# Cross-attention and quantised FFN on eight cores: the w3 load behind c's last reader, group 1's products issued by half, and 256-column filling products in the tail

## The chip, the cores and the metric

The kernel runs on all 8 cores of one Trainium2 chip. Each core works on its own 4 of the 32 sequences; nothing is exchanged. The metric is the device time of the slowest core in microseconds (us), lower is better. A profiled execution also gives each core's span, from its first to its last instruction.

## The reference

For each sequence x (64 channels x 512 positions) and a context c of the same shape:

```
x = x + xattn(layernorm(x), c)        # linear attention, 8 heads of 64
x = x + ffn(layernorm(x))

xattn(q, ctx):
    q, k, v = Wq q, Wk ctx, Wv ctx                 # 512 x 512, split into 8 heads
    q = softmax over a head's 64 channels / 8;  k = softmax over the 512 positions
    context = k v^T;  out = context^T q;  out = Wo out + bo
    return out / |out|_channels * g * 8            # norm over the 64 channels

ffn(x):
    h = layernorm(x) * gamma + beta
    h = fq(h) fq(w1)^T + b1;  h = gelu(h)
    return fq(h) fq(w3)^T + b3
fq(x) = round(x / s) * s, s = max|row| / 127       # int8 fake quantisation by row
```

## The kernel before, in words

A core has NB = 4 sequences (b = 0 to 3). The attention runs sequence by sequence, the FFN on two groups g of two sequences (128 rows each). All five engines run instruction lists that are written out by hand; waits are on semaphores, so each engine's order is the order of the calls at the end of its function, and an engine that waits holds all that is behind it.

**Attention.** `guard(b, n)` (TensorE, L1074) makes coarse logits in bank A, `maximum(b, n)` (VectorE, L750 and L752) takes their maxima, `k_row` and `q_rows` turn these into rows (TensorE L1083, L1090; the copy on ScalarE L475, L479). `logits(b, n)` (TensorE, L1112 to L1116) makes the exact logits less the maximum, `exp` (ScalarE, L486) exponentiates, `kv` and `m_rows` (TensorE, L1129, L1141) form the context with Wv and Wo folded in, `m_sums` and `m_normalise` (VectorE) scale it, `attend(b, j)` (TensorE, L1159) applies it to a quarter of the positions, `head_sums` and `divide` (VectorE, L777, L784) divide by the softmax sums, `halve` (GpSimd) or `heads_last` (VectorE) adds up the heads, and `normalise` (L831) applies the norm.

**FFN.** `residual_transpose(g)` (TensorE, L1197) turns the attention result, `ffn(g, ...)` on VectorE is a chain of steps named in FFN_V: x1 (residual, L848), nm, x1g, z (layernorm), amax1, s1, inv1 (scale), round1, tr_0 (half of the transposed rows, L873), u (scaled product, L893), then after gelu on ScalarE the same again: top, s2, inv2, round2, tr_1, f. Group 1 does u and f in halves of 256 columns (u_0, u_1, f_0, f_1). On TensorE each product is three calls: `ffn_transpose` (L1220), `ffn_bias` (bias or residual through a diagonal matrix, L1238) and `ffn_matmul` (L1254). The weights w1 and w3 are quantised on the core: `weight_max` (VectorE, L809), `weight_rows` (GpSimd, L342), `weight_transposes` (TensorE, L1173), `weight_copy` (ScalarE), and the rows of scales by `weight_scales`, `weight_inverses`. w3 is loaded into the memory of the context rows `c_rows`.

**Filling products.** `keep_warm(stage, n)` (TensorE, L1266) issues n products of a zero tile over 512 columns whose result nobody reads: in stage "start" into bank G, in stages "head" and "tail" into bank U. TensorE takes its list in order, so a real product waits for the filling ones ahead of it.

**Loads.** SyncE issues 17 loads in a row, the last w1 (L249). Then it waits until all readers of `c_rows` are done and issues w3, the two residual tiles xr and the FFN rows (L255 to L258), and at the end the three stores of the output.

Of the kernel before, what the change touches and what calls it, by code (L numbers as in the profile page):

```python
# [18 lines left out]
F32 = mybir.dt.float32  # L19
# [4 lines left out]
ALU = mybir.AluOpType  # L24
# [4 lines left out]
P = 128  # L29
# [11 lines left out]
WARM_MATMULS = 11  # L41
# [12 lines left out]
    "warm", "magic", "neg_magic", "identb", "wk_lo0", "q_sel", "g8", "ident16",  # L54
# [24 lines left out]
def build(nc, x2, c2, ctxT, xg, wq2, wk2, wv, woT, bo, g2, rowsB, w1, w3, out):  # L79
# [14 lines left out]
    with ExitStack() as es:  # L94
# [131 lines left out]
        def _(sp):  # L226
# [22 lines left out]
            sp.dma_start(fw_raw[0][:, :, :], w1).then_inc(w_in[0], 16)  # L249
            sp.wait_ge(c_lo0_v, 1)  # L250
# [16 lines left out]
        def _(pool):  # L267
# [93 lines left out]

            memset("ones_c0", cA[0][C:KK, :].bitcast(F32), 1.0)
            memset("ident", ident[:, :], 0.0)
            memset("M0", Mblk[0][:, :, :], 0.0)
            memset("nmk0", nmk[:, :, :, :], 0.0)
            memset("nmq0", nmq[:, :, :, :], 0.0)
            affine("ident1", ident, ALU.not_equal, 1.0, 0, [-1, P], 1)
            memset("ones_c3", cA[3][C:KK, :].bitcast(F32), 1.0)
            memset("hsel", hsel[:, :], 1.0)
            memset("ones_c2", cA[2][C:KK, :].bitcast(F32), 1.0)  # L370
            memset("M1", Mblk[1][:, :, :], 0.0)
            wk_lo1()
            memset("ones_c1", cA[1][C:KK, :].bitcast(F32), 1.0)
            wq_lo()
            affine("hsel1", hsel, ALU.is_ge, 0.0, C * GUARD, [1, HID], -C)
            memset("A1", Aext[C:KK, :, C:C + 1], 1.0)
            memset("A0", Aext[0:C, :, C:C + 1], 0.0)
            memset("M0a", Mblk[0][0:C, :, P:P + 1], 1.0)
            memset("M1a", Mblk[1][0:C, :, P:P + 1], 1.0)
            affine("hsel2", hsel, ALU.is_ge, 0.0, C - 1 - C * GUARD, [-1, HID], C)  # L380
            c_lo(1)
            memset("M0b", Mblk[0][C:P, :, P + 1:MW], 1.0)
            memset("A2", Aext[C:KK, 1:H, 0:C], 0.0)
            c_lo(2)
            q_n(1)
            memset("M1b", Mblk[1][C:P, :, P + 1:MW], 1.0)
            q_lo(1)
            q_n(2)
            c_lo(3)
# [4 lines left out]
            halve(0, 0, 3)  # L394
            weight_rows(0, 1)
            q_n(3)
            weight_rows(0, 2)
            weight_rows(0, 3)
# [3 lines left out]
            q_lo(3)  # L402
# [3 lines left out]
            first_bias_scaled()  # L406
            halve(1, 1, 1)
            halve(1, 1, 2)
            halve(1, 1, 3)
            weight_rows(1, 0)  # L410
            weight_rows(1, 1)
            halve(2, 0, 1)
            residual_bias(0)
            weight_rows(1, 2)
            halve(2, 0, 2)
            weight_rows(1, 3)
            halve(2, 0, 3)
# [14 lines left out]
        def _(act):  # L432
# [123 lines left out]
            c_again(0)  # L556
            wk_hi()
            wq_hi()
            c_again(1)
            k_row(0)  # L560
            prep_q(0)
            exp(0, 0)
            exp(0, 1)
            prep_c(1)
            prep_c(2)
            a_copy(0)
            exp(0, 2)
            prep_c(3)
# [907 lines left out]
```

## Time and profile before

| | us |
|---|---|
| median of 3 runs | 96.2 (96.19 to 96.21) |
| the profiled execution | 96.2 |
| its span on the eight cores | 94.3 to 94.5 |
| of it outside the span of the slowest core (core 2) | 1.7 |
| granted TensorE clock, every core | 1.00 |

The profile is of core 2. Its page gives busy time and the state of each engine in 40 slices; the chain of waits follows the work that ended last back through what released it; the timeline lists instructions in order of time, with the idle time ahead of them in square brackets.

### The profile page before, as it was taken

How to read it: one execution, taken by the hardware profiler on the slowest of the kernel's cores; microseconds unless marked ns; L12 is line 12 of the kernel's file. 1: busy time of each engine (PE TensorE's matmuls, PEld its weight loads, DVE VectorE, ACT ScalarE, POOL GpSimd, SP SyncE). 2: the span in 40 equal slices, each digit the busy share in tenths (PEclk: the TensorE clock that was granted, in tenths of full speed). 3: DMA queues.
4: the chain of work that ended last, by engine and by line, in shares of the span. 5: the costliest groups of instructions: out<-in, count | busy, mean ns of one | idle time of the engine just before them, and what ended most of it. 6: DMA issues, size and time to landing. Idle time of an engine off the chain costs nothing.

```text
span 94.5 us, 1735 instructions; the slowest of 8 cores (94.3 to 94.5 us)
## 1 busy us (share of the span) xinstructions
PE 90.9 (96%) x559; PEld 59.6 (63%) x563; DVE 75.1 (79%) x221; ACT 57.3 (61%) x122; POOL 53.0 (56%) x72
## 2 busy tenths in 40 slices
PE   4976999999999999999999999999899999999998
PEld 1322574466854878877678777758897355665562
DVE  1099999989999689996965988789979889935940
ACT  5514399588746965955467785463769965476300
POOL 6899838426000898899675736789788100059100
DMA  0699996000000049993000000000000000000023
GB/s 21 189 170 276 204 327 260 0 0 7 3 0 0 0 121 358 297 243 104 0 0 0 0 7 0 0 0 0 0 0 3 0 7 0 0 0 0 0 111 111
DMA packets 2810, 6.66 MB, mean 71 GB/s; under 512 B 498, under 2 KB 1138, under 8 KB 2418
## 3 DMA queue, kind: packets, MB, share of 16 engines
q1 hardware_dynamic: 2802, 6.56, 24.6%
q8 instruction: 4, 0.07, 0.3%
q14 instruction: 4, 0.03, 0.2%
HBM read 6.04 MB, written 0.52 MB: 69 GB/s over the span
## 4 chain that ended last, share of the span: by engine, by line
PE 89%; POOL 4%; DVE 3%; ACT 1%; issue 1%; POOLq 0%
PE G L1129 15%; PE U L1159 14%; PE U L1266 14%; PE A L1074 8%; PE B L1112 4%; PE B L1115 4%; PE B L1113 4%; PE B L1116 4%; PE G L1141 3%; PE G L1266 3%; PE A L1254 2%; PE A L1238 2%; PE A L1159 2%; PE B L1254 2%; PE B L1238 2%; PE X L1173 1%
## 5 line engine op out<-in xcount | busy, mean ns | idle before, releaser
L1129 PE MATMUL G<-Ek,cT 128*65 128x512 f32 x32 | 16.3, 592 | 0.0
L1159 PEld LDWEIGHTS U<-Mblk,Eq 128*128 128x128 f32 x112 | 14.2, 190 | 2.6 <-issue 1.7
L1159 PE MATMUL U<-Mblk,Eq 128*128 128x130 f32 x112 | 15.2, 278 | 0.3 <-ACT Eq L486 0.3
L1266 PE MATMUL U<-warm 128*128 128x512 bf16 x59 | 15.2, 379 | 0.1
L486 ACT ACTIVATE Ek<-B 128x512 f32<-128x512 f32 x16 | 9.2, 592 | 6.9 <-PE B L1113 6.7
L750 DVE TENSOR_REDUCE nmk<-A 128x1 bf16<-128x512 f32 x16 | 10.8, 678 | 0.7 <-PE A L1074 0.5
L752 DVE TENSOR_REDUCE nmq<-A 128x8 bf16<-128x512 f32 x16 | 10.7, 681 | 0.3 <-PE A L1074 0.2
L486 ACT ACTIVATE Eq<-B 128x512 f32<-128x512 f32 x16 | 9.0, 590 | 3.0 <-PE B L1116 2.7
L1266 PEld LDWEIGHTS U<-warm 128*128 128x128 bf16 x63 | 6.0, 98 | 6.6 <-issue 1.7
L784 DVE TENSOR_TENSOR V<-U,rs 128x512 f32<-128x512 f32 x14 | 9.6, 686 | 0.3
L1074 PE MATMUL A<-cS,wkS 128*128 128x512 f32 x16 | 8.4, 545 | 1.4 <-DVE nmk L750 0.7
L318 POOL TENSOR_TENSOR t<-V 128x512 f32<-128x512 f32 x6 | 8.0, 1335 | 3.0 <-DVE V L784 2.9
L1266 PE MATMUL G<-warm 128*128 128x512 bf16 x24 | 7.8, 469 | 1.3 <-DVE magic L898 1.3
L305 POOL TENSOR_SCALAR qn<-x_rows,ry_p,nmr 64x512 f32<-64x512 f32 x3 | 2.3, 764 | 11.2 <-DVE nmr L742 8.0
L360 POOL TENSOR_TENSOR xr<-xr,Ek 128x512 f32<-128x512 f32 x2 | 2.5, 1274 | 10.2 <-ACT Ek L506 10.2
L1115 PE MATMUL B<-qS,wqS 128*128 128x512 f32 x16 | 8.1, 506 | 0.0
L1112 PE MATMUL B<-wkS,cS 128*128 128x512 f32 x16 | 7.9, 492 | 0.0
L1074 PE MATMUL A<-wqS,qS 128*128 128x512 f32 x16 | 7.5, 473 | 0.0
L777 DVE RECIPROCAL rs<-U 128x8 f32<-128x8 f32 x14 | 2.9, 204 | 5.0 <-PE U L1159 4.8
L1116 PE MATMUL B<-qA,wqA 72*128 72x512 f32 x16 | 6.4, 398 | 0.0
L1113 PE MATMUL B<-wkA,cA 65*128 65x512 f32 x16 | 6.3, 397 | 0.0
L1074 PEld LDWEIGHTS A<-cS,wkS 128*128 128x128 f32 x16 | 3.0, 189 | 4.3 <-DVE nmk L750 1.2
(175 smaller groups left out, 200.3 us busy)
## 6 DMA issues: line engine op xcount, KB each, us to landing
fw_raw<-w SPq DMA_DIRECT2D x1, 1024.0 KB, 7.1
c_rows<-w SPq DMA_DIRECT2D x1, 1024.0 KB, 5.5
ffn_rows<-rowsB SPq DMA_DIRECT2D x1, 1024.0 KB, 9.7
c_rows<-c SPq DMA_DIRECT2D x4, 128.0 KB, 5.4
x_rows<-x SPq DMA_DIRECT2D x4, 128.0 KB, 5.3
xr<-xg SPq DMA_DIRECT2D x2, 256.0 KB, 6.0
cT<-ctxT SPq DMA_DIRECT2D x1, 390.0 KB, 6.2
wk_raw<-wk SPq DMA_DIRECT2D x1, 256.0 KB, 3.0
```

The lines of the kernel that those rows point to most:

```text
L486: act.activation(dst, B[n % 2][:, :], ACT.Exp).then_inc(exp_a, 1)
L750: ins = dve.tensor_reduce(nmk[:, b, n, GUARD:KK], guard_bank(i), AX, ALU.max, negate=True)
L752: ins = dve.tensor_reduce(nmq[:, b, n - 4, GUARD:KQ], guard_bank(i).rearrange("p (h d) -> p h d", h=H), AX, ALU.max, negate=True)
L784: dve.tensor_tensor(V[j // 2][:, j % 2, :, :].rearrange("p (q h) c -> p q h c", q=NP), u_buffer(b, j)[:, :].rearrange("p (q s) -> p q s", ...
L1074: pe.matmul(guard_bank(i), lhsT, rhs, start=True, stop=True).then_inc(guard_t, 1)
L1112: pe.matmul(bank, cS[b][:, cols], wkS[:, :], start=True, stop=False)
L1113: last = pe.matmul(bank, cA[b][:, cols], wkA[b % 2][:, :], start=False, stop=True)
L1115: pe.matmul(bank, wqS[:, cols], qS[b][:, :], start=True, stop=False)
L1116: last = pe.matmul(bank, wqA[:, cols], qA[b][:, :], start=False, stop=True)
L1129: last = pe.matmul(G[0:KK, :], cT[:, b, j, :], Ek[b % 2][:, j, :], start=j == 0, stop=j == NJ - 1)
L1159: last = pe.matmul(bank[:, q * UW:q * UW + MW], Eq[b][:, q, j * P:(j + 1) * P], Mblk[b % 2][:, q, :], start=True, stop=True)
L1266: pe.matmul(bank[:, 0:512], warm[:, 0:P], warm[:, :], start=True, stop=True)
```

## The change

Five edits are in it:

1. SyncE issues xr[0], xr[1] and the FFN rows right behind w1, ahead of the waits on the context's readers; only w3 stays behind those waits. `c_again(3)` and `c_again(2)`, the copies that w3's load waits for, stand elsewhere on ScalarE.
2. `ffn_bias` and `ffn_matmul` take the half as an argument and are called once for each half of group 1.
3. `keep_warm` in stage "tail" issues products of 256 columns. The tail has 60 filling products of 512 columns before and 60 of 256 after; "start" has 24 before and 24 after (10 instead of 11 ahead of the first `guard`), "head" 3 in both.
4. ScalarE's gelu table is loaded behind `weight_copy(0, 1)` in place of behind `weight_copy(1, 1)`.
5. The order of the calls on GpSimd, ScalarE, VectorE and TensorE is another one in most places.

Its core as a diff:

```diff
             sp.dma_start(fw_raw[0][:, :, :], w1).then_inc(w_in[0], 16)
+            sp.dma_start(xr[0][:, :], xg[0]).then_inc(xr_in[0], 16)
+            sp.dma_start(xr[1][:, :], xg[1]).then_inc(xr_in[1], 16)
+            sp.dma_start(ffn_rows[:, :, :], rowsB).then_inc(ffn_in, 16)
             sp.wait_ge(c_lo0_v, 1)
...
             sp.dma_start(fw_raw[1][:, :, :], w3).then_inc(w_in[1], 16)
-            sp.dma_start(xr[0][:, :], xg[0]).then_inc(xr_in[0], 16)
-            sp.dma_start(xr[1][:, :], xg[1]).then_inc(xr_in[1], 16)
-            sp.dma_start(ffn_rows[:, :, :], rowsB).then_inc(ffn_in, 16)
...
-            def ffn_bias(g, i):
+            def ffn_bias(g, i, half):
...
-                for half in range(1 + g):
-                    pe.matmul((B[1], A)[g][:, half * 512:half * 512 + width], diag[2 * g + i],
-                              (b1s, x1b[g][:, :])[i][:, half * width:(half + 1) * width], start=True, stop=False)
+                pe.matmul((B[1], A)[g][:, half * 512:half * 512 + width], diag[2 * g + i],
+                          (b1s, x1b[g][:, :])[i][:, half * width:(half + 1) * width], start=True, stop=False)
...
-                bank = G if stage == "start" else U
+                bank, width = (G, N) if stage == "start" else (U, N if stage == "head" else N // 2)
                 for _ in range(n):
-                    pe.matmul(bank[:, 0:512], warm[:, 0:P], warm[:, :], start=True, stop=True)
+                    pe.matmul(bank[:, 0:width], warm[:, 0:P], warm[:, 0:width], start=True, stop=True)
...
             c_lo0()
-            wk_lo0()
             input_stats(0)
             maximum(0, 0)
...
+            rsqrt("p0", "seed")
+            wk_lo0()
...
             rsqrt("r1", "w")
             ffn(0, "s2")
-            rsqrt("r1", "seed", "s", "q1", "q2", "r", "y")
+            rsqrt("r1", "seed")
             ffn(0, "inv2")
+            rsqrt("r1", "s", "q1", "q2", "r", "y")
             ffn(1, "z", "amax1", "s1", "inv1", "round1_0", "round1_1", "tr_0", "u_0", "u_1", "top_0", "part", "top_1")
-            ffn(1, "s2", "inv2", "round2_0", "round2_1")
+            ffn(1, "s2", "inv2", "round2_0", "round2_1", "tr_1")
             ffn(0, "f")
-            ffn(1, "tr_1", "f_0", "f_1")
+            ffn(1, "f_0", "f_1")
```

**TensorE behind the last attention product, before.** U and L1266 are filling products, B is group 0's bank, X<-ident,Y is group 1's `residual_transpose`.

```order
L1266 MATMUL U<-warm 128x512 x3
L1220 MATMUL B<-ident,z 128x128 x4
L1266 MATMUL U<-warm 128x512 x3
L1238 MATMUL B<-Ek 128x512
L1266 MATMUL U<-warm 128x512 x3
L1254 MATMUL B<-wT,hT 128x512 x4
L1266 MATMUL U<-warm 128x512 x6
L1197 MATMUL X<-ident,Y 128x128 x4
```

The same place after (L1264 fills):

```order
L1264 MATMUL U<-warm 128x256 x6
L1221 MATMUL B<-ident,z 128x128 x4
L1264 MATMUL U<-warm 128x256
L1238 MATMUL B<-Ek 128x512
L1264 MATMUL U<-warm 128x256 x4
L1252 MATMUL B<-wT,hT 128x512 x4
L1264 MATMUL U<-warm 128x256 x4
L1198 MATMUL X<-ident,Y 128x128 x4
```

The real products stand as before; 15 filling products stay 15, at half the columns.

**TensorE at group 1's first product (bank A), before.** G and U<-ident,z are its transposes.

```order
L1266 MATMUL U<-warm 128x512 x6
L1220 MATMUL G<-ident,z 128x128 x2
L1220 MATMUL U<-ident,z 128x128 x2
L1238 MATMUL A<-Ek 128x256 x2
L1266 MATMUL U<-warm 128x512
L1254 MATMUL A<-wT,hT 128x256 x8
L1238 MATMUL B<-xr,Ek 128x512
```

After:

```order
L1264 MATMUL U<-warm 128x256 x6
L1221 MATMUL G<-ident,z 128x128 x2
L1221 MATMUL U<-ident,z 128x128 x2
L1238 MATMUL A<-Ek 128x256 x2
L1252 MATMUL A<-wT,hT 128x256 x8
L1264 MATMUL U<-warm 128x256 x2
L1238 MATMUL B<-xr,Ek 128x512
```

The filling product between group 1's bias and its product is gone (at the second product too), and both bias halves still stand ahead of both product halves.

**GpSimd at the start, before.** VectorE's first copy waits for the AFFINE_SELECT of `ident`, which comes right behind these.

```order
L280 MEMSET cA 1x512
L280 MEMSET ident 128x128
L280 MEMSET Mblk 128x520
L280 MEMSET nmk 128x1040
L280 MEMSET nmq 128x1152
```

After:

```order
L280 MEMSET nmq 128x1152
L280 MEMSET nmk 128x1040
L280 MEMSET Mblk 128x520
L280 MEMSET ident 128x128
L275 ISA
L275 AFFINE_SELECT ident<-ident 128x128
```

The memset of cA has moved from ahead of `ident` to behind it.

## Rows read from the trace of the kernel before

**Rows 1.** The page: span and busy time by engine.

```profile
span 94.5 us, 1735 instructions; the slowest of 8 cores (94.3 to 94.5 us)
...
PE 90.9 (96%) x559; PEld 59.6 (63%) x563; DVE 75.1 (79%) x221; ACT 57.3 (61%) x122; POOL 53.0 (56%) x72
```

**Rows 2.** Chain of waits in order of time (start, us, what), core 2, attention.

```profile
40.53 1.08 PE U L1159 x8
...
65.72 1.09 ACT Eq L486 x2
...
71.22 0.45 PE X L1173 x8
```

**Rows 3.** The same view, core 2, behind the last attention product.

```profile
76.85 0.44 PE X L1197 x4
...
82.70 1.29 PE U L1266 x6
...
84.22 0.92 PE A L1238 x4
...
85.36 0.87 PE A L1254 x8
...
91.43 2.59 PE U L1266 x12
```

**Rows 4.** Timeline of VectorE, core 2: start, us, line; idle before in brackets.

```profile
75.56 0.76 DVE L831 SCALAR_TENSOR_TENSOR Y<-ry_n,Y 128x256 f32<-128x256 f32 x2
...
77.33 0.75 DVE L848 SCALAR_TENSOR_TENSOR x<-X,g,xr 128x512 f32<-128x512 f32 x1 [0.34 <-PE X L1197]
...
82.70 0.62 DVE L882 TENSOR_SCALAR z<-z,inv 128x256 f32<-128x256 f32 x2
84.33 0.29 DVE L873 TENSOR_SCALAR hT<-U 128x256 bf16<-128x256 f16 x1 [1.01 <-PE U L1220]
85.94 0.91 DVE L893 SCALAR_TENSOR_TENSOR x_rows<-A,sc,swB 128x256 f32<-128x256 f32 x2 [1.32 <-PE A L1254]
...
88.35 0.62 DVE L882 TENSOR_SCALAR x_rows<-x_rows,inv 128x256 f32<-128x256 f32 x2
...
91.13 0.92 DVE L893 SCALAR_TENSOR_TENSOR x_rows<-A,sc,swB 128x256 f32<-128x256 f32 x2 [1.31 <-PE A L1254]
```

**Rows 5.** Timeline of TensorE, core 2, second half of group 1's transposes.

```profile
83.94 0.28 PE L1220 MATMUL U<-ident,z 128*128 128x128 f16 x2
...
89.12 0.27 PE L1220 MATMUL U<-ident,x_rows 128*128 128x128 f16 x2
```

**Rows 6.** Timeline of ScalarE, core 2: the first instruction behind the gelu table.

```profile
77.02 0.63 ACT L548 ACTIVATE x_rows<-x_rows 128x512 f32<-128x512 f32 x1 [0.57 <-DVE x_rows L893]
```

**Rows 7.** Timeline of SyncE's queue, core 2: the issue of w3.

```profile
33.15 0.33 SPq L255 DMA_DIRECT2D c_rows<-w  x1
```

**Rows 8.** Timeline of VectorE, core 2: the first reads of w3.

```profile
40.85 1.27 DVE L809 TENSOR_REDUCE fw_am<-c_rows 128x1 f32<-128x512 f32 x2
```

**Rows 9.** Timeline of the start, core 2, all engines.

```profile
0.81 0.52 POOL L280 MEMSET cA<- 1x512 f32 x1 [0.29 <-POOLq L1469]
...
4.48 0.63 ACT L435 ACTIVATE wkS<-wk_raw 128x512 fp32r<-128x512 f32 x1
...
5.55 0.69 DVE L718 TENSOR_TENSOR cS<-c_rows,cS 64x512 fp32r<-64x512 f32 x1
```

**Rows 10.** The same copy of wk on core 3, by its tile: ns, start.

```profile
L435 ACT ACTIVATE wkS<-wk_raw x1: 630/630/630, 5.6 to 5.6; 128x512 fp32r<-128x512 f32 x1
```

**Rows 11.** VectorE's layernorm step x1g, by its line: ns min/median/max, first and last start.

```profile
L855 DVE SCALAR_TENSOR_TENSOR z<-x,fmv,ffn_rows x2: 743/930/1117, 63.1 to 78.8; 128x512 f32<-128x512 f32 x2
```

**Rows 12.** Timeline of GpSimd, core 2, beside the first of these.

```profile
62.90 0.81 POOL L342 TENSOR_SCALAR c_rows<-c_rows,fw_inv,magic 128x512 f32<-128x512 f32 x1
```

**Rows 13.** Core 4, 1 to 6 us, by line: count, busy us, mean ns, idle before.

```profile
L1266 PE MATMUL G<-warm 128*128 128x512 bf16 x11 | 4.9, 632 | 1.3 <-DVE magic L898 1.3
```

**Rows 14.** Windows, core 2: stretch, length, busy (count) of PE, PEld, DVE, ACT, POOL; clock.

```profile
5.60:9.00 3.40, 1.98 (x8) 0.90 (x8) 3.37 (x8) 0.59 (x2) 3.14 (x5) 1.00 0.83 218
```

More of the change, by code:

```diff
@@ L360, in residual_scaled @@
                 pool.tensor_tensor(x1b[g][:, :], x1b[g][:, :], rsw[1], ALU.mult).then_inc(pool_done, 1)
+            memset("nmq0", nmq[:, :, :, :], 0.0)
+            memset("nmk0", nmk[:, :, :, :], 0.0)
+            memset("M1", Mblk[1][:, :, :], 0.0)
+            memset("ident", ident[:, :], 0.0)
+            affine("ident1", ident, ALU.not_equal, 1.0, 0, [-1, P], 1)
+            memset("hsel", hsel[:, :], 1.0)
+            wk_lo1()
+            memset("A1", Aext[C:KK, :, C:C + 1], 1.0)
             memset("ones_c0", cA[0][C:KK, :].bitcast(F32), 1.0)
-            memset("ident", ident[:, :], 0.0)
+            memset("A0", Aext[0:C, :, C:C + 1], 0.0)
@@ L364, in _ @@
+            affine("hsel1", hsel, ALU.is_ge, 0.0, C * GUARD, [1, HID], -C)
+            affine("hsel2", hsel, ALU.is_ge, 0.0, C - 1 - C * GUARD, [-1, HID], C)
             memset("M0", Mblk[0][:, :, :], 0.0)
-            memset("nmk0", nmk[:, :, :, :], 0.0)
-            memset("nmq0", nmq[:, :, :, :], 0.0)
-            affine("ident1", ident, ALU.not_equal, 1.0, 0, [-1, P], 1)
+            memset("ones_c2", cA[2][C:KK, :].bitcast(F32), 1.0)
+            memset("M0b", Mblk[0][C:P, :, P + 1:MW], 1.0)
@@ L912, in _ @@
             q_lo0()
[L913 to L927 removed]
+            input_stats(2)
+            input_moments(1)
@@ L928, in _ @@
+            maximum(0, 4)
+            maximum(0, 5)
+            rsqrt("p1", "w")
+            maximum(0, 6)
+            rsqrt("p1", "seed")
+            maximum(0, 7)
+            rsqrt("p1", "s", "q1", "q2")
+            maximum(1, 0)
+            input_moments(2)
+            rsqrt("p1", "r", "y")
+            input_shift("p1")
+            q_sel()
+            maximum(1, 1)
+            identity_copy("ident16", ident16)
+            input_stats(3)
             maximum(1, 2)
             maximum(1, 3)
-            input_moments(3)
@@ L968, in _ @@
-            maximum(2, 7)
-            head_sums(0, 3)
-            m_normalise(1, 1)
-            divide(0, 3)
-            maximum(3, 0)
             weight_max(1, 0)
             weight_max(1, 1)
+            maximum(2, 6)
+            head_sums(0, 2)
+            m_sums(1)
+            divide(0, 2)
+            maximum(2, 7)
+            m_normalise(1, 0)
+            m_normalise(1, 1)
+            head_sums(0, 3)
+            maximum(3, 0)
+            divide(0, 3)
             head_sums(1, 0)
@@ L988, in _ @@
+            rsqrt("n0", "seed", "sq")
+            g_scale()
+            rsqrt("n0", "s")
             head_sums(1, 3)
-            maximum(3, 4)
+            divide(1, 3)
             rsqrt("n0", "q1")
-            divide(1, 3)
-            maximum(3, 5)
             m_sums(2)
@@ L1288, in _ @@
             k_row(0)
-            keep_warm("start", 4)
+            keep_warm("start", 5)
             logits(0, 0)
@@ L1294, in _ @@
             guard(0, 4)
+            guard(0, 5)
             kv(0, 0)
-            guard(0, 5)
-            kv(0, 1)
             guard(0, 6)
@@ L1378, in _ @@
             guard(3, 7)
+            attend(2, 0)
+            kv(3, 0)
             logits(3, 1)
-            attend(2, 0)
+            logits(3, 2)
             q_rows(3)
-            kv(3, 0)
-            logits(3, 2)
+            attend(2, 1)
             kv(3, 1)
-            attend(2, 1)
             logits(3, 3)
```

322 lines of the change are left out of this document (147 added, 175 removed), and 12 rows, old and new, of the table POOL_STEPS.

## The prediction

> **What bounds the kernel now.** I read the page first, then the chain of waits in order of time, then the timelines of VectorE and TensorE behind the last attention product, and last the start on several cores. The page gives TensorE 96% busy [rows 1], but that counts the filling products, so the share says little; what matters is where the end of a real product is waited for. The chain splits the span in three. **Start**, to about 12 us: TensorE waits for VectorE, GpSimd and the loads. **Attention**, to 71.67 us (71.22 + 0.45): the chain lies on TensorE with few breaks [rows 2]; its real work is unchanged, so only breaks can be won or lost there. The largest is 1.09 us in which the last two exponentials are waited for at 65.72; the calls around it stand as before. **Tail**, from 71.67 us: the chain still lies on TensorE [rows 3], but here many of its pieces are filling products, and VectorE, whose steps depend on each other, stands idle several times until a TensorE product is done [rows 4]. There the kernel is bound by filling products that are too long. Behind the last real product the filling no longer counts: VectorE makes f_0 and f_1 from 91.13 to 92.05, and the store's issue and landing take the remaining 2.45 us to 94.5.
>
> **Base of the sum.** The profiled execution took 96.2 us, like the median; 94.5 of it is the span [rows 1] and 1.7 lies around it. All terms are changes of the span of the slowest core.
>
> **The tail, step by step.** The price of a filling product is 2.59 / 12 = 0.216 us for 512 columns [rows 3]; eight real products over 256 columns take 0.87, so 0.109 each, which I take for the new filling product.
>
> A. Group 1's residual transposes. Between the last attention product and them stand 15 filling products; at half width they give back 15 x (0.216 - 0.109) = 1.6 us, so TensorE could start at 76.85 - 1.6 = 75.2. The rows they need come from VectorE at 75.56 + 0.76 = 76.32 [rows 4], so VectorE is late next and TensorE will stand idle for about 1.1 us. VectorE's x1 waited 0.34 us for these transposes, and cannot start before 77.33 - 0.34 = 76.99, when the step ahead of it ends. The transposes themselves need 0.48 (76.85 to 77.33) and a start of some 0.15 to 0.3 behind their data, so x1 lands between: 77.0 to 77.2 in place of 77.33. **-0.2** (between 0 and -0.34).
>
> B. Group 1's first transposes. VectorE ends the two halves of round1 at 83.0 and 83.32; the transposes start at 84.00, when six filling products that began at 82.70 are over [rows 3], and tr_0 waits 1.01 us for them [rows 4]. After the change six products of half width begin earlier and take 0.65 us, and the transposes follow their data. The second one's data at 83.32 and 0.15 us to start (the distance at the second product: round2 ends at 88.97, the transpose starts at 89.12) [rows 4, 5] gives 83.47 against 83.94 [rows 5], and the bias follows right behind: **-0.45**. What could be late next is the diagonal matrix on ScalarE, which now comes behind three more copies; inv2 of group 0 is computed 0.7 us earlier on VectorE and so releases those copies earlier. I find it ready 0.1 to 0.2 us ahead of need, so I keep the whole term and put the lower bound at -0.25.
>
> C and D. The filling product between bias and product of group 1 is gone, at the first and the second product: 0.216 each, since the chain goes from the end of the first bias (84.22 + 0.92 = 85.14) to the product at 85.36 [rows 3]: **-0.43**. This is no cost elsewhere: the product needs tr_0, done 0.3 us behind the transposes, and the bias takes 0.92.
>
> E. Group 0's second product lies between group 1's two. VectorE's steps from u_0 to the end of round2 take 88.97 - 85.94 = 3.03 us. TensorE's work in that time is group 1's second half (0.44), six short filling products (0.65), and group 0's bias and product, of as many columns as group 1's (0.92 + 0.87): 2.9 us, so it stays hidden, by little: 0. The second transposes already follow their data by 0.15 us: 0. Putting tr_1 ahead of group 0's f lets f fill the 1.31 us in which f_0 waits [rows 4]: 0 either way.
>
> Sum of the tail: -0.2 - 0.45 - 0.43 = **-1.1** (between -0.7 and -1.25).
>
> **Edits priced at nothing.** The products "by half": the order of TensorE's instructions is the same, both bias halves still stand ahead of both product halves. The gelu table load: behind it ScalarE still waited 0.57 us for its next input [rows 6], so taking it out of that place saves nothing; at the new place ScalarE waits for w3's transposes anyhow, and the copy behind it is read only 6 us later. The loads: VectorE's first read of w3 came 2 us after it had landed (issue at 33.15, landing 5.5 us later, read at 40.85 behind other work without a wait) [rows 7, 8], so an earlier w3 wins nothing by itself; xr and the FFN rows go last behind w1 in the queue and are first read at 50 us.
>
> **The start.** GpSimd's memset of cA (0.52 us, 0.58 with its gap) leaves the way to `ident`, so VectorE's c_lo0, which ended at 6.24 [rows 9], ends at 5.66, and wk_lo0 (0.6 us) moves out of the way of the first maximum. On core 2 that brings the first guard product from 6.3 to 5.7. But the same product needs wkS, and on cores 1, 3, 6 and 7 that copy begins only at 5.4 to 5.6 because wk lands later: on core 3 it ends at 5.6 + 0.63 = 6.2 [rows 10], against 4.48 + 0.63 on core 2. The slowest core counts, so the first product moves by 0.1 there. Further on VectorE pays wk_lo0, a copy and a statistics step between its maxima, and I find `logits(1, 0)` on such a core within 0.1 of its place. I take **-0.1**, with ends of -0.6 (all cores like core 2) and +0.2.
>
> **Attention.** Adding TensorE's pieces in the new order from `logits(1, 0)` to 45 us, and VectorE's beside them, every product finds its maximum, division or exponential ready 0.3 to 0.6 us before it is its turn. One wait of before goes: `attend(1, 0)` took 1.08 us at 40.53 [rows 2] where the others take 0.89, as it waited for a division and its bank. **-0.2**, between -0.4 and +0.5, since margins of 0.3 us are thin.
>
> **Sum:** -1.1 - 0.1 - 0.2 = -1.4, so 96.2 - 1.4 = **94.8 us**.
>
> **Rivals.**
> *The start counts in full* (94.3): wk lands late on no core, or VectorE is what binds even there; -0.6 instead of -0.1. For it: in before every core passed the start at the same time in spite of the landings. Against it: wkS at 6.2 is a plain floor.
> *The new order loses in the attention* (95.6): VectorE's margins are eaten up. The step x1g took 1.12 us beside GpSimd's rounding of w3 and 0.74 without it [rows 11, 12], 0.37 more. Two to three such meetings at places with under 0.3 us to spare cost 0.8 and leave 95.6. Against it: such meetings are in before's 94.5 as well. The Trainium skill (SBUF — State Buffer, "SBUF: two separate sides") says that VectorE with two SBUF inputs and GpSimd lock each other out of a shared port for a whole instruction; the one row bears it out in direction, as the excess is about half of GpSimd's 0.81.
> *TensorE's clock falls in the tail* (96.6, slower than before). The granted clock was 1.00 everywhere in before, while filling left TensorE no idle time behind 71.7. After the change it stands idle for about 1.1 us ahead of the residual transposes, 1.1 us ahead of group 0's second transposes and 0.5 us ahead of the weight inverses. At the start, before its rise, 11 filling products took 4.9 us on core 4, 0.445 each [rows 13], 2.06 times the 0.216 of later: the levels of 1.2 and 2.4 GHz (the granted clock printed for that stretch is 1.00 all the same, so a fall is read more surely from durations). If it falls before 83.5 us, bias and first product half of group 1 (0.92 + 0.44) cost 1.36 more, and the work behind them piles up in front of the second transposes for 0.4 more: 1.8 in all, 94.8 + 1.8 = 96.6; were it low to the end, 4 us. It decides from the point where one core of eight falls. Against it: between 5.6 and 9.0 us TensorE was busy for only 1.98 of 3.4 us and the granted clock stayed 1.00 [rows 14]. The Trainium skill (TensorE: Matmul & The Clock Gate, "What's actually happening") has the throttled state as the default and activity as what releases it; by that rule less filling is a risk, and the trace of before has no stretch as thin as those of the new tail.
>
> **Chances.** Forecast 0.55, start in full 0.18, attention loses 0.12, clock falls 0.15. Within the forecast the bounds of the tail (-0.7 to -1.25), start and attention give 94.4 to 95.5. The range 94.0 to 96.0 takes in the first three cases but for their ends, about 0.8. A measurement can tell 0.2% (0.2 us) from no change: faster by more 0.82 (the first three but for 0.03), within it 0.04, slower 0.14.
>
> **What the profile after would show.** A: VectorE's wait ahead of x1 shrinks from 0.34 towards 0.15, TensorE idle about 1 us before the transposes. B: VectorE's wait for tr_0 falls from 1.01 to about 0.5. C, D: both waits of 1.3 us ahead of u_0 and f_0 fall by 0.2. Start: the first guard at 5.7 on core 2 and 6.3 on core 3. Wrong if the granted clock is below 1.00 in the tail on any core, if VectorE's y for group 1 (75.56) does not move or comes later, or if a diagonal on ScalarE is what the bias waits for.

## The result, and the profile after

| | before | after |
|---|---|---|
| median of 11 executions, us | 96.21 | **97.67** |
| lowest to highest | 96.12 to 96.90 | 96.59 to 98.50 |
| ratio to before, 95% interval | | 1.0113 (1.0092 to 1.0133) |
| median over all cores and executions, span | 94.4 (77 executions beside the experiments) | 94.8 |
| cores with a granted clock below 1.00 | none in 76 of these 77 | 10 of 88, in 6 of 11 executions |

The change made the kernel slower by about 1.1%, where I forecast 94.8 us. Ratios, here and below, leave out executions more than 1.5% above the fastest of their kernel, medians count all of them, and the one execution of before that the table leaves out took 110.45 us with four cores at a clock of 0.83 to 0.88. The second half of the table is the first thing to see. An ordinary core became 0.4 us longer, and the execution takes as long as its slowest core, which now lies about 1.1 us above the ordinary one: 97.67 less the 1.75 us around the span is 95.9. The falls of the clock are only a part of this: the five executions without one took 96.59 to 97.10, the six with one 97.67 to 98.50.

The page of after, of its slowest core, answers to [rows 1]:

```profile
span 96.1 us, 1741 instructions; the slowest of 8 cores (94.4 to 96.1 us)
...
PE 88.3 (92%) x563; PEld 60.4 (63%) x563; DVE 77.0 (80%) x221; ACT 58.0 (60%) x122; POOL 53.2 (55%) x72
...
PEclk9999999999999999999999999999999999966999
```

TensorE is busy for 88.3 us in place of 90.9 in spite of the longer span, which is the thinner filling. VectorE is busy for 77.0 in place of 75.1, although it does the same work: a first sign that some of its instructions got longer. And in two slices of the tail the clock row shows a 6.

**VectorE in the tail, after, core 2** (as [rows 4]). L882 x2 is round1, L873 tr_0 and tr_1, L893 u and f:

```profile
82.75 1.68 DVE L882 TENSOR_SCALAR z<-z,inv 128x256 f32<-128x256 f32 x2
84.92 0.29 DVE L873 TENSOR_SCALAR hT<-U 128x256 bf16<-128x256 f16 x1 [0.48 <-PE U L1221]
86.39 0.91 DVE L893 SCALAR_TENSOR_TENSOR x_rows<-A,sc,swB 128x256 f32<-128x256 f32 x2 [1.18 <-PE A L1252]
...
89.94 0.29 DVE L873 TENSOR_SCALAR hT<-U 128x256 bf16<-128x256 f16 x1 [0.53 <-PE U L1221]
...
91.39 0.92 DVE L893 SCALAR_TENSOR_TENSOR x_rows<-A,sc,swB 128x256 f32<-128x256 f32 x2 [0.50 <-PE A L1252]
```

The wait ahead of tr_0 fell from 1.01 to 0.48 us as forecast, but the two halves of round1 took 1.68 us where they took 0.62 [rows 4]. GpSimd in the same stretch:

```profile
83.02 1.26 POOL L360 TENSOR_TENSOR xr<-xr,Ek 128x512 f32<-128x512 f32 x1 [9.23 <-ACT Ek L506]
```

This is the residual scaling of group 0 (xs0). ScalarE's scales, which it waits for, are ready earlier now. Before the change it began when round1 was over (core 2):

```profile
83.72 1.27 POOL L360 TENSOR_TENSOR xr<-xr,Ek 128x512 f32<-128x512 f32 x1 [10.17 <-ACT Ek L506]
```

Now it begins between the two halves of round1. TensorE behind it:

```profile
83.25 0.27 PE L1221 MATMUL G<-ident,z 128*128 128x128 f16 x2 [0.35 <-DVE z L882]
84.54 0.27 PE L1221 MATMUL U<-ident,z 128*128 128x128 f16 x2 [1.01 <-issue]
84.70 1.10 PE L1238 MATMUL A<-Ek 128*128 128x256 f32 x4
```

The first half is transposed early, at 83.25; the second half only at 84.54 against 83.94 before [rows 5]. All eight cores show this.

**The start, after, core 2.** VectorE, and GpSimd beside it:

```profile
18.43 0.69 DVE L750 TENSOR_REDUCE nmk<-A 128x1 bf16<-128x512 f32 x1
19.15 1.33 DVE L710 CAST ident<-ident 128x128 f16<-128x128 f32 x1
20.41 0.68 DVE L731 BATCH_NORM_STATS2 pst<-x_rows 64x6 f32<-64x512 f32 x1
21.01 1.26 DVE L750 TENSOR_REDUCE nmk<-A 128x1 bf16<-128x512 f32 x2
```

```profile
19.12 1.28 POOL L311 TENSOR_TENSOR qS<-qn,qS 64x512 fp32r<-64x512 f32 x1
20.48 1.27 POOL L296 TENSOR_TENSOR cS<-c_rows,cS 64x512 fp32r<-64x512 f32 x1
```

The cast of the identity matrix to 16 bits (`ident16`) stood elsewhere before the change (core 2):

```profile
33.13 0.22 DVE L710 CAST ident<-ident 128x128 f16<-128x128 f32 x1
```

The new order puts it at 19.15, 0.03 us behind the start of GpSimd's `q_lo(1)`, and it takes 1.33 in place of 0.22. Here VectorE sets the pace: TensorE transposes the next maxima (`k_row(1)`) behind the reduction of 21.01. Core 2 before, then after:

```profile
22.34 0.41 PE L1083 MATMUL X<-identb,nmk 128*65 128x128 bf16 x4
```

```profile
22.43 0.38 PE L1084 MATMUL X<-identb,nmk 128*65 128x128 bf16 x4 [0.75 <-DVE nmk L750]
```

The first product of the kernel had begun at 5.70, in place of 6.29. So core 2 had gained at the start, and lost it again at this one cast.

**The clock.** Core 4 and core 2 of after in stretches of 2 us; behind the stretch and its length stand busy us and count of TensorE, its weight load, VectorE, ScalarE and GpSimd, then the granted clock:

```profile
81.00:83.00 2.00, 1.61 (x14) 1.09 (x13) 1.86 (x5) 1.62 (x5) 0.00 (x0) 1.00 0.00 0
83.00:85.00 2.00, 0.73 (x5) 0.62 (x6) 1.52 (x3) 0.65 (x2) 1.89 (x2) 0.92 0.00 0
85.00:87.00 2.00, 2.00 (x7) 1.33 (x7) 0.21 (x1) 0.00 (x0) 1.90 (x2) 0.50 0.00 0
87.00:89.00 2.00, 2.00 (x11) 1.33 (x10) 1.00 (x3) 0.45 (x2) 0.00 (x0) 0.73 0.00 0
```

```profile
83.00:85.00 2.00, 0.74 (x6) 0.56 (x7) 1.52 (x3) 0.64 (x2) 1.90 (x2) 1.00 0.00 0
85.00:87.00 2.00, 2.00 (x15) 1.65 (x14) 0.82 (x3) 0.09 (x1) 1.90 (x2) 1.00 0.00 0
```

Both cores do the same until 84.5; then core 4's clock stands at 0.50, the lower of its two levels (1.2 and 2.4 GHz), for some 3 us and core 2's does not. TensorE of core 4:

```profile
80.92 0.38 PE L1221 MATMUL B<-ident,x_rows 128*128 128x128 f16 x4 [0.96 <-ACT x_rows L534]
...
84.54 0.27 PE L1221 MATMUL U<-ident,z 128*128 128x128 f16 x2 [1.02 <-issue]
84.67 2.04 PE L1238 MATMUL A<-Ek 128*128 128x256 f32 x4
86.50 1.82 PE L1252 MATMUL A<-wT,hT 128*128 128x256 bf16 x8
```

Bias and product take 2.04 and 1.82 us where core 2 shows 1.10 and 1.04, and f_0 starts at 92.91 in place of 91.39: 1.5 us for that core, and so for the execution. Printed as a mean over the span this is only 0.982.

### The profile page after: what moved, and what is told of

It reads as the page before. It is cut to its first block, busy times and chain, and to the rows that moved or that the text cites. A ratio compares the mean times of both kernels' runs of the same rounds, so it can differ in the third digit from the quotient of the medians.

```text
span 96.1 us, 1741 instructions; the slowest of 8 cores (94.4 to 96.1 us)
## 1 busy us (share of the span) xinstructions
PE 88.3 (92%) x563; PEld 60.4 (63%) x563; DVE 77.0 (80%) x221; ACT 58.0 (60%) x122; POOL 53.2 (55%) x72
## 4 chain that ended last, share of the span: by engine, by line
PE 66%; DVE 26%; issue 5%; DVEq 0%
PE U L1160 13%; PE G L1130 10%; PE G L1264 8%; PE A L1075 7%; PE B L1113 4%; PE B L1114 4%; PE A L1238 3%; DVE V L784 3%; DVE nmk L750 3%; DVE nmq L752 3%; PE A L1252 3%; PE B L1116 2%; PE B L1117 2%; PE U L1264 2%; DVE am L869 1%
## 5 line engine op out<-in xcount | busy, mean ns | idle before, releaser
L1264 PE MATMUL U<-warm 128*128 128x256 bf16 (+1 forms) x63 | 9.5, 278 | 0.0
L1264 PE MATMUL G<-warm 128*128 128x512 bf16 x24 | 8.2, 486 | 1.3 <-DVE magic L898 1.3
L1113 PE MATMUL B<-wkS,cS 128*128 128x512 f32 x16 | 8.8, 549 | 0.0
L1264 PEld LDWEIGHTS U<-warm 128*128 128x128 bf16 x63 | 6.2, 99 | 2.4 <-issue 1.4
L1116 PE MATMUL B<-qS,wqS 128*128 128x512 f32 x16 | 7.3, 454 | 0.0
L1264 PEld LDWEIGHTS G<-warm 128*128 128x128 bf16 x24 | 2.5, 117 | 4.9 <-issue 2.6
```

What stands on the lines that cost most here:

```text
L1113: pe.matmul(bank, cS[b][:, cols], wkS[:, :], start=True, stop=False)
L1116: pe.matmul(bank, wqS[:, cols], qS[b][:, :], start=True, stop=False)
L1264: pe.matmul(bank[:, 0:width], warm[:, 0:P], warm[:, 0:width], start=True, stop=True)
```

## Experiments

Theory: the change loses by (1) the stretched round1, (2) the stretched cast and (3) falls of the clock on single cores in the thinly filled tail; without them it would be worth about what I forecast. Rival: the new order is worse in many places, or the by-half products or early loads cost the time, and repairing single instructions gives little back. The kernels ran in three groups of four, each group beside runs of before on its own chip (its median 96.21 or 96.22 each time). In what follows "ordinary core" is the median over all cores of all executions; it was 94.4 in before on each of the three chips.

**1. xs0 behind round1** (after, otherwise unchanged):

```diff
                 step(f"xs{g}")
                 pool.wait_ge(rsw_a[1], 1)
+                if g == 0:
+                    pool.wait_ge(ffn_v[1], ffn_at(1, "round1_1"))
```

> The changed kernel with one wait more: GpSimd's first scaling of the residual (L360, 1.26 us) starts only when VectorE has ended both halves of round1. In the changed kernel it began at 83.02, 0.27 behind the first half, and the two halves together took 1.68 us in place of 0.62. Theory 'port': the two wait for each other, so round1 falls back to 0.62 and every later step of the FFN comes 1.0 us earlier on a core with full clock; cores at full clock go from 94.4 to 94.9 down to 93.4 to 93.9. Rival 'order': the late second half has another cause (its own data, or the transposes), then the 1.68 us stay and the span does not move. On the clock both theories say nothing: it may still fall on some core, which then shows about 1.5 us more than the others, and since TensorE's idle time ahead of the second transposes shrinks by 1 us it may fall less often.

Measured: median 95.89 (95.48 to 97.89), ratio 0.9956 (0.9940 to 0.9971), ordinary core 93.7. Faster than before by this alone. VectorE, core 2 (lines are numbered two higher here):

```profile
82.50 0.62 DVE L884 TENSOR_SCALAR z<-z,inv 128x256 f32<-128x256 f32 x2
```

GpSimd's scaling begins at 83.29 and nobody waits for it. No core of 96 showed a clock below 1.00. In three of 12 executions one core was 1.6 to 2.5 us longer than the ordinary one at full clock; these I come back to under 6.

**2. ident16 back at its old place** (after, otherwise unchanged):

```diff
             maximum(1, 1)
-            identity_copy("ident16", ident16)
...
             divide(0, 1)
+            identity_copy("ident16", ident16)
```

> The changed kernel with the copy of the identity to 16 bit (L710) put back from behind maximum(1, 1) to behind divide(0, 1), where it stood before. In the changed kernel it took 1.33 us at 19.15 beside GpSimd's q_lo(1) (19.12 to 20.40) where it took 0.22 before, and TensorE's k_row(1) came at 22.43, as late as in the kernel before, though everything up to 18 us had run 0.9 to 1.2 us earlier. Theory 'port': without the copy there, k_row(1) comes 0.7 to 1.1 us earlier and the end of the attention with it, unless another wait takes over on the way. Rival 'VectorE is full anyway': k_row(1) moves by the copy's own 0.2 us at most, and the end not at all.

Measured: median 96.78 (95.69 to 98.00), ratio 0.9997 (0.9971 to 1.0023), ordinary core 94.0, against 94.8 in after. The cast takes 0.22 us again, here on core 0 by its line (ns min/median/max, first and last start):

```profile
L710 DVE CAST ident<-ident x1: 218/218/218, 33.0 to 33.0; 128x128 f16<-128x128 f32 x1
```

It gives 0.8 us back to the ordinary core, and the median lies 0.9 below that of after. It comes out level with before and not below it: round1 still takes 1.68 to 1.69 us on every core of the profiled execution, the clock fell on 6 of 96 cores, and three executions had a core of 95.8 to 96.3 at full clock as their slowest.

**3. The width of the filling products by itself**, in both directions. before_short_fill is before with the tail's filling products at 256 columns:

```diff
-                bank = G if stage == "start" else U
+                bank, width = (G, N) if stage == "start" else (U, N if stage == "head" else N // 2)
...
-                    pe.matmul(bank[:, 0:512], warm[:, 0:P], warm[:, :], start=True, stop=True)
+                    pe.matmul(bank[:, 0:width], warm[:, 0:P], warm[:, 0:width], start=True, stop=True)
```

> The kernel before with one edit: the filling products of the tail over 256 columns, same places, same numbers (60). All of the order of before stays. Theory 'clock': TensorE stands idle in the tail as in the changed kernel, and on one or more of the eight cores in most runs the granted clock falls near 84 us; those cores show a clock below 1.00 and 1 to 2 us more span, and the run is as long as before or longer. Cores at full clock gain: by my sum of the filling terms (-0.2, -0.45 and half of -0.43 for the two single filling products) about 0.9 us, so 93.5. Rival 'the order is what costs': the clock stays at 1.00 on all cores, and the run is 0.9 us faster than before in every execution.

after_wide_fill is after with 512 columns in the tail (`(U, N)` in place of the second pair).

> The changed kernel with the filling products of the tail over 512 columns again, same places and numbers. Theory 'clock': TensorE has no idle time left in the tail, no core falls below 1.00, and the spread of the runs (96.6 to 98.5) closes to some 0.3 us. The time itself: the filling again stands ahead of the transposes, so ahead of group 1's it costs up to 0.65, and the scaling of the residual on GpSimd starts later and may miss round1; I expect 95.8 to 96.6. Rival 'spread from elsewhere' (loads, start): cores still fall or the spread stays at 1 us and more with the clock at 1.00.

Measured: before_short_fill median 96.79 (95.55 to 96.89), ratio 1.0016 (0.9979 to 1.0052). It is two kernels in one: its four executions without a fall took 95.55 to 95.77, ordinary core 93.7, so the narrow products give 0.7 us, where I expected 0.9; the eight others took 96.7 to 96.9, each with one or two cores at 0.982 that were 1.1 to 1.4 us longer (10 cores of 96). after_wide_fill had median 96.94 (96.23 to 98.50), ratio 1.0030 (1.0006 to 1.0054), ordinary core 94.35, and no fall. Two of the things I expected of it missed: it should have taken 95.8 to 96.6, and the spread should have closed to 0.3 us, but six executions had a core of 95.6 to 96.8 at full clock (see 6). So the spread of after is not the clock's alone. Nor does this kernel differ from after by the width alone. Its GpSimd scaling starts later, behind round1, which takes 0.62 again on all eight cores; core 2:

```profile
82.93 0.62 DVE L882 TENSOR_SCALAR z<-z,inv 128x256 f32<-128x256 f32 x2
```

```profile
83.71 1.27 POOL L360 TENSOR_TENSOR xr<-xr,Ek 128x512 f32<-128x512 f32 x1 [9.86 <-ACT Ek L506]
```

The fair comparison for the width is therefore xs0_behind_round1, narrow and with round1 at 0.62 too: 94.35 against 93.7, again about 0.65.

The price of thin filling is shown by before_short_fill in the order of before too, without any stretched instruction. TensorE of before_short_fill, on core 1 of the profiled execution (no fall there), stood idle twice for over a microsecond:

```profile
76.80 0.63 PE L1197 MATMUL X<-ident,Y 128*128 128x128 f32 x4 [1.21 <-DVE Y L831]
...
81.91 0.38 PE L1220 MATMUL B<-ident,x_rows 128*128 128x128 f16 x4 [1.35 <-ACT x_rows L534]
```

**4. Idle time or narrow products?** Two kernels take these apart. before_short_more_fill is before_short_fill with more of the narrow products in the idle stretches:

```diff
-            keep_warm("tail", 6)
+            keep_warm("tail", 15)
             residual_transpose(1)
...
-            keep_warm("tail", 1)
+            keep_warm("tail", 12)
             ffn_transpose(0, 1, 0)
-            keep_warm("tail", 6)
+            keep_warm("tail", 8)
```

> The kernel before with filling products of 256 columns in the tail, and more of them where before_short_fill left TensorE idle: 15 in place of 6 ahead of group 1's residual transposes (idle 1.21 us there), 12 in place of 1 ahead of group 0's second transposes (1.35 us), 8 in place of 6 ahead of group 1's first ones (0.40 us). If idle time of TensorE in the tail is what made the granted clock fall in 10 of 96 cores of before_short_fill, none or nearly none falls here, and nearly all executions take 95.5 to 95.8 us (ratio about 0.994). If the falls have another cause (columns per product, say), they stay at about 8 of 12 executions, with 96.8 us. If the added products delay real ones, the core median rises from 93.7 by up to 0.3 us.

before_wide_less_fill is before with products of 512 columns, but 29 in place of 60 (the 13 counts of the tail go from 3, 3, 3, 6, 10, 9, 1, 6, 1, 3, 2, 1, 12 to 1, 2, 1, 3, 5, 5, 0, 3, 0, 2, 1, 0, 6).

> The kernel before with filling products of 512 columns as they are, but 29 in place of 60 of them in the tail, spread as before_short_fill's 60 of 256 columns are. It separates the two readings of the clock falls of before_short_fill (10 of 96 cores). If the idle time of TensorE is what counts, falls come here as well: several of some 90 cores at 0.982, and executions of 96.7 to 97 us beside others of 95.6. If products of 256 columns are what lets the clock fall, none falls here, and all take 95.6.

Measured: with more narrow products no core of 88 showed the 0.982 of a fall (two showed 0.998). With fewer wide ones it fell on 15 of 96, in 9 of 12 executions (median 96.42; the three without a fall 95.39 to 95.62). The first result has a weakness: no kernel that was run on its chip showed a fall. both_fixes_more_fill (under 5), with narrow products and its idle stretches filled, ran on the chip of the 15 falls and had none on 64 cores. So at either width the clock fell where TensorE had stood idle in the tail, and not where these stretches were filled. The same picture on core 2 of before_wide_less_fill:

```profile
81.00:83.00 2.00, 1.05 (x8) 1.00 0.00 0
83.00:85.00 2.00, 2.00 (x9) 0.65 0.00 0
85.00:87.00 2.00, 2.00 (x10) 0.50 0.00 0
87.00:89.00 2.00, 2.00 (x9) 0.99 0.00 0
```

(TensorE alone: busy, count, clock.) It fell when it was fully busy again, behind idle stretches of 1.44 and 0.41 us:

```profile
81.54 0.38 PE L1220 MATMUL B<-ident,x_rows 128*128 128x128 f16 x4 [1.44 <-ACT x_rows L534]
81.76 0.81 PE L1266 MATMUL U<-warm 128*128 128x512 bf16 x3
82.98 0.27 PE L1220 MATMUL G<-ident,z 128*128 128x128 f16 x2 [0.41 <-DVE z L882]
83.20 0.27 PE L1220 MATMUL U<-ident,z 128*128 128x128 f16 x2
83.32 1.77 PE L1238 MATMUL A<-Ek 128*128 128x256 f32 x4
```

The time of before_short_more_fill missed my expectation: it should have been 95.5 to 95.8 and was 96.32 (95.89 to 96.66), ratio 1.0001 (0.9985 to 1.0018), ordinary core 94.15. On core 0 the real work was where I expected it, with a span of 93.8; on core 6 the last two store issues took longer:

```profile
91.35 1.18 SPq L231 DMA_DIRECT2D out<-x_rows  x2
```

Core 0 shows 0.82 for the same pair. Core 6's real work had come 0.35 us later, its two issues took 0.36 longer, and its span was 94.8. Why issues slow down on some of its cores I did not find.

**5. Both repairs together** (the edits of 1 and 2, on after):

> The kernel after, with the ident16 copy back behind divide(0, 1) and group 1's residual scaling on GpSimd held until round1_1 is done. If the two stretched VectorE instructions are what the change lost, and their effects add, a core without disturbance has a span of about 93.2 us (median core of the single repairs: 94.0 and 93.7; of after 94.6), so the best executions take about 95.0 us. If the first collision's gain is eaten by the second place (TensorE's queue stands anyway), the core median stays at 93.7 and the best at 95.5. TensorE's clock: the filling is as in after; if an idle stretch of 1 us just ahead of group 1's first transposes is what makes it fall, no core shows a granted clock of 0.982 (as with xs0_behind_round1, none of 96); if the thin tail alone does it, several of 96 do. Single cores 1.5 to 2.5 us longer than the rest at clock 1.00 stay in some executions if they come from the start of the changed order.

Measured: **94.98 us** median (94.61 to 95.24, 5 executions), ratio **0.9857** (0.9829 to 0.9884), ordinary core 92.85, where I expected 93.2, and no fall on 40 cores. This beats before by 1.4% and after by 2.7 us. The gains add: from after, the repair of round1 alone gave 94.8 - 93.7 = 1.1, that of the cast alone 94.8 - 94.0 = 0.8, and both together 94.8 - 92.85 = 1.95. VectorE, core 2, beside the rows of after above:

```profile
81.70 0.62 DVE L884 TENSOR_SCALAR z<-z,inv 128x256 f32<-128x256 f32 x2
82.80 0.29 DVE L875 TENSOR_SCALAR hT<-U 128x256 bf16<-128x256 f16 x1 [0.48 <-PE U L1223]
84.27 0.91 DVE L895 SCALAR_TENSOR_TENSOR x_rows<-A,sc,swB 128x256 f32<-128x256 f32 x2 [1.18 <-PE A L1254]
...
89.30 0.92 DVE L895 SCALAR_TENSOR_TENSOR x_rows<-A,sc,swB 128x256 f32<-128x256 f32 x2 [0.50 <-PE A L1254]
```

A form of it has its two longest idle stretches filled (10 in place of 4 products ahead of group 1's residual transposes, 17 in place of 10 ahead of group 0's second ones):

> both_fixes with 10 in place of 4 filling products ahead of group 1's residual transposes and 17 in place of 10 ahead of group 0's second transposes (0.65 and 0.76 us of the 0.87 and 0.96 us in which TensorE stood idle there). If both_fixes is safe from clock falls only by luck of few executions, this one is the safe form: no granted clock below 1.00, best time as both_fixes, 94.6 to 95.2 us. If the added products delay real ones, the median core rises from 92.85 by 0.1 to 0.3 us.

Measured: median 95.71 (95.29 to 96.85), ratio 0.9936 (0.9915 to 0.9956), no fall on 64 cores; I had expected 94.6 to 95.2. The added products delayed nothing in the span (ordinary core 92.8), but the time around the span grew: the profiled execution took 95.88 with a slowest span of 93.2, so 2.7 us (1.9 to 2.9 in the eight) where the other kernels show 1.7 to 1.8. The cause is open. Forty cores without a fall are few, so how safe both_fixes is from one is open as well. So is whether it is safe from cores that are long at full clock: both_fixes_more_fill, on another chip, had one execution with cores of 94.9 and 94.5.

**6. The loads.** Two kernels ask whether the early issue of xr and the FFN rows matters, for the time and for the single long cores at full clock. before_loads_early is before with this edit alone, both_fixes_loads_late is both_fixes without it:

```diff
             sp.dma_start(fw_raw[0][:, :, :], w1).then_inc(w_in[0], 16)
+            sp.dma_start(xr[0][:, :], xg[0]).then_inc(xr_in[0], 16)
+            sp.dma_start(xr[1][:, :], xg[1]).then_inc(xr_in[1], 16)
+            sp.dma_start(ffn_rows[:, :, :], rowsB).then_inc(ffn_in, 16)
```

> The kernel before with nothing changed but SyncE's issue of xr[0], xr[1] and the FFN rows behind w1 in place of behind w3. Theory 1 (those 1.5 MB delay inputs on some core): single cores at 95.5 to 97 in several of 12 executions, median of the others 94.4. Theory 2 (only the changed order at the start is thin): all as before, 96.2 us, cores 94.3 to 94.6. It is also edit 1 of the change by itself, which I priced at nothing.

> The kernel both_fixes with the loads of xr[0], xr[1] and the FFN rows back behind w3, as before the change. It tells what makes single cores 1.5 to 2.5 us longer than the others at clock 1.00 (7 of 96 cores in after_wide_fill, 3 of 96 in xs0_behind_round1, none in before). Theory 1: the 1.5 MB issued at 10 to 12 us compete with the last loads of x, c and the transposed context on this or another core, so with them back no core is long, and the spread of the executions closes to about 0.3 us. Theory 2: the loads do not matter, and the new order at the start has no room for a late wk or x, so the long cores stay as in both_fixes. Median core equal to both_fixes within 0.1 under either.

Measured: before_loads_early 96.22 (96.15 to 96.41), ratio 0.9991 (0.9978 to 1.0004), all 88 cores 94.3 to 94.7; both_fixes_loads_late 95.06 (94.89 to 95.55), ratio 0.9879 (0.9854 to 0.9904), ordinary core 92.9. The loads cost and give nothing, as I had priced them. That they make the long cores is out for the order of before (none of 88). For the new order it stays open, since neither both_fixes nor both_fixes_loads_late had such a core (none of 40 and of 48).

Two further executions of after_wide_fill, which had had a core of 95.6 to 96.8 at full clock in 6 of 12:

> One more look at after_wide_fill, whose executions held single cores of 95.6 to 96.8 us at clock 1.00 beside 94.3 for the rest (6 of 12). If such a core is caught: by the theory of late inputs, its TensorE waits 1.5 to 2 us longer for wk, x or their copies ahead of 22.4 us, and everything behind is shifted as a whole; by the theory of the last stores, it reaches 71.2 us like the others and the time goes behind f_1 (91.4).

> As after_wide_fill_2, a second look with the same two readings: a shift ahead of 22.4 us (late inputs), or time lost behind f_1.

Neither caught a core of that length (96.78 us with spans 94.0 to 95.1, and 96.54 with 94.1 to 94.8), but the spread of the first shows where a core's place is decided. Its core 2 (span 95.1), first ScalarE, then TensorE:

```profile
5.82 0.63 ACT L435 ACTIVATE wkS<-wk_raw 128x512 fp32r<-128x512 f32 x1 [1.24 <-DMA wk_raw<-wk]
```

```profile
6.59 0.71 PE L1075 MATMUL A<-cS,wkS 128*128 128x512 f32 x2 [0.88 <-ACT wkS L435]
...
23.27 0.38 PE L1084 MATMUL X<-identb,nmk 128*65 128x128 bf16 x4 [0.74 <-DVE nmk L750]
```

Core 4 (span 94.0) has the copy of wk at 4.53, the first product at 5.71 and the transpose at 22.20, and every later landmark of core 2 lies 1.05 to 1.07 us behind core 4's to the end. So what a core loses ahead of this transpose arrives in full at the end. Wk is not all of it: core 2's first statistics step, which waits for x, also began 0.53 us later than core 4's (6.21 and 5.68), and core 0, with its first product at 5.70 and its statistics step at 6.07, reached the transpose only at 22.93. In before core 3 too waits for the late wk, and loses nothing by it. Its TensorE:

```profile
6.39 0.71 PE L1074 MATMUL A<-cS,wkS 128*128 128x512 f32 x2 [0.56 <-ACT wkS L435]
...
8.22 0.50 PE L1074 MATMUL A<-cS,wkS 128*128 128x512 f32 x1 [0.67 <-DVE nmk L750]
```

The first pair of products starts between 6.29 and 6.39 on the eight cores, and the third product at 8.20 to 8.22 on all of them, released by VectorE's first maximum, which stands behind c_lo0 [rows 9], wk_lo0 and the first statistics step. The new start has shortened this chain, and with it the cover over the loads. In both_fixes the slowest core, core 6, is the one on which both x and wk land last (its statistics step starts at 6.67 where the others have 5.68 to 6.18, its copy of wk at 5.82; the transpose of `k_row(1)` at 22.34 where core 2 has 21.29). That the cores 1.6 to 2.5 us longer are the same thing, only later, is likely and not shown.

## Why the prediction was wrong

Two steps failed, and both in the same way: the sum took VectorE's round1 (in term B) and the cast `ident16` (the "copy" in the term of the start) at what they take alone, 0.62 and 0.22 us, and they took 1.68 and 1.33 where the new order and the earlier scales put them beside a GpSimd instruction. Repairing both gives the ordinary core 1.95 us. The third loss, the falls of the clock, stood among the rivals, with too small a chance. To the 92.85 of both_fixes the two instructions add 1.95, which makes 94.8, and the slowest core of after lies 1.1 above that, by falls and by late cores: 95.9 + 1.75 = 97.67.

With both repaired the median is 94.98 us, where I said 94.8, but that nearness is in part luck. All my terms were changes of the slowest core. Forecast: -1.4. Measured on the slowest core of both_fixes: 93.3 at the median of five executions against 94.5, so -1.2; on the ordinary core 92.85 - 94.4 = -1.55. On core 2 the parts do not match the forecast: start -1.05, attention +0.2, tail -0.95.

- **Tail, term A** (-0.2): the wait ahead of x1 shrank from 0.34 to 0.15 us. From the last weight transposes to round1, before takes 82.70 - 71.06 = 11.64 and both_fixes 81.70 - 70.18 = 11.52 (core 2): -0.12. Right.
- **Tail, term B** (-0.45): **the step that failed and cost most.** I named the diagonal on ScalarE as what could be late next and kept round1 at its 0.62 us. The wait of tr_0 did fall by 0.53, but round1 grew by 1.06: from its start to the second half's transposes before takes 83.94 - 82.70 = 1.24 and after 84.54 - 82.75 = 1.79, +0.55 in place of -0.45. In the trace of before, round1 ended 0.4 us ahead of GpSimd's scaling, and the change moves ScalarE's scales, which release that scaling, forward. I asked who waits for VectorE and not who would now run beside it. With round1 repaired the same stretch is 82.42 - 81.70 = 0.72, so -0.52.
- **Tail, terms C and D** (-0.43): from the second half's transposes to f_0 it is 89.30 - 82.42 = 6.88 in both_fixes in place of 91.13 - 83.94 = 7.19, so -0.31: the right sign, forecast 0.12 too large. **E**: 0; nothing in the rows speaks against it.
- **Start** (-0.1): **the second step that failed.** After reaches `k_row(1)` at 22.79 on its latest core and before at 22.36, so +0.4: the copy that the sum lets VectorE pay between its maxima is the cast, moved at its old 0.22 us to a place where TensorE waits for VectorE, and it came to 1.33. The floor, the late wk, held: in both_fixes, with the cast at 0.22 again, core 2 reaches the transpose 1.05 us earlier than before, but the latest core at 22.34, 0.02 earlier, and in the two other kernels with both repairs the latest came at 22.09. What I did not see is that the rest of the gain spreads the cores by up to 1 us.
- **Attention** (-0.2): **failed, by a little.** From `k_row(1)` to the last weight transposes both_fixes takes 70.18 - 21.29 = 48.89 and before 71.06 - 22.34 = 48.72: +0.2, not -0.2. No run shows which wait took the place of the one that I had let go.
- **Edits priced at nothing**: the loads are shown to be nothing for the time. The by-half products and the gelu table were not tried singly; nothing in the rows speaks against their price.
- **Rival "the new order loses"** (95.6, 0.12): the right mechanism at the wrong places. I had priced a meeting of VectorE and GpSimd from x1g at 0.37 us each; the two that counted cost 1.06 and 1.11, three times that.
- **Rival "the clock falls"** (96.6, 0.15): it came true on single cores, and the price of 1.8 us was near the 1.5 measured on core 4. But the three idle stretches that I had named (0.85, 0.96 and 0.30 us on core 2 of after) were there without any fall on 96 cores of xs0_behind_round1, 40 of both_fixes and 48 of both_fixes_loads_late. It fell on 10 of 88 in after and on 6 of 96 in ident16_back, where the stretched round1 opens one more, of 1.0 us, behind them. So in after the falls hang on the step that failed in term B. What I had against the rival, a stretch with 1.98 of 3.4 us busy at full clock [rows 14], was one core in one execution; an event that strikes one core in ten easily stays out of one trace, and still decides the time of more than half of the executions, since the slowest of eight cores counts.

The two meetings have one shape. GpSimd starts 0.03 us ahead of the cast (19.12 and 19.15), and the cast ends at 20.48, 0.08 behind GpSimd's end at 20.40. GpSimd starts at 83.02, between the two halves of round1, and the second half ends at 84.43, 0.15 behind GpSimd's 84.28. In both, VectorE's instruction takes one input from SBUF and writes to SBUF. The instructions beside GpSimd's next step at 20.48, a statistics step from SBUF (0.68) and a reduction from PSUM (0.63 each), were not stretched. The Trainium skill (SBUF — State Buffer, "SBUF: two separate sides") has it that the lock on the pair of ports shared with GpSimd is taken for a whole instruction not only by a VectorE instruction with two SBUF inputs but also by one in a two-port mode, and that the one that starts later waits for all of the other. The trace agrees in this: the stretched ones have one SBUF input, started 0.03 us too late or in the course of GpSimd's 1.26 us, and ended 0.08 and 0.15 us behind it. In which mode they ran, no row shows. My prediction had drawn only on the first half of that rule.

## What to carry to other kernels

When an edit moves VectorE's or GpSimd's instructions, or what releases them, lay the two timelines over each other at the new places: a cast or scalar step from SBUF to SBUF that took 0.2 to 0.3 us alone grew here by about 1.1 us beside a GpSimd step of 1.3. Filling products can be made narrower only as far as TensorE's idle stretches allow: here those of 0.3 to 0.96 us did no harm on 184 cores of three kernels, and one more of 1.0 us behind them brought the falls. Count the falls over all cores and executions, since a profile's page shows one core, and a fall only as a mean of 0.982. And a wait at the start that all cores share may be what hides the loads: take it away and the spread of the landings goes into the time of the slowest core.

## What the hardware showed that I had not expected

- A cast of 128 x 128 took 0.22 us alone and 1.33 to 1.35 beside one GpSimd step of 1.28; two scalar steps of 128 x 256 took 0.62 alone and 1.68 beside one of 1.26.
- TensorE's clock fell to its lower level (0.50) for some 3 us with no single idle stretch over 1.5 us: behind 1.21, 1.35 and 0.40 us before_short_fill showed it on 10 of 96 cores, and behind 0.87, 0.96 and about 0.3 us xs0_behind_round1 on none of 96, while after, with 1.02 us more just ahead of the bias product, showed it on 10 of 88. In the two kernels of before's order it made the core 1.0 to 1.4 us longer, on core 4 of after 1.5.
- A core that is late at the start stays late: in after_wide_fill_2 core 2, with wk and x late, was 1.07 us behind core 4 at the transpose of `k_row(1)` and 1.1 us at the end of its span (95.1 and 94.0).
